# First stage of an attention-and-experts kernel: from one tile at a time to groups of four, with the expert biases moved to the experts

### What does this kernel compute?

```python
xn = _layernorm(x, axis=-1)
x  = x + attn(xn) + ffn(xn)

# attn: h = rmsnorm(xn) * norm_w;  u = h @ Win + b_in;  causal convolution of 4 taps
#       hc = einsum('bdr,drs->bds', hc, A) + u_t * Bv;  y = einsum('bds,ds->bd', hc, Cv)
#       return y @ Wout + b_out + xn

# ffn:
s = softmax(xn @ centroids.T + expert_biases)             # 16 scores per token
topk_vals, topk_idx = top_k(s, 2)
routed = sum_k topk_vals[k] * (xn @ Wr[topk_idx[k]].T + br[topk_idx[k]])
shared = (xn @ (Ws[0] + Ws[1]).T + bs[0] + bs[1]) / 2
return xn + routed + shared
```

### Which lines change?

The first stage works by groups of four tiles. One load and one store move four tiles, with three group buffers for X (RX = 3), three for the normalised rows (RN = 3) and two for the sums (RA = 2). The small operations of statistics, exponent, gates and places are done once for a group. The normalising moves from VectorE to ScalarE, four tiles ahead. The 16 score columns are appended to the shared experts' weights, so that one product gives both; transposes, shared product and projection have two PSUM buffers each. The scatters of a group follow each other on GpSimd, after the group's last places. The expert biases leave the first stage: in the second stage each expert tile's buffer is first filled with its expert's bias row, 128 times over, by a transfer, and VectorE adds the product to it. The channel constants move from GpSimd, behind the last scatter, to VectorE, in twelve parts between tiles of groups 1 to 6. The loops of the first stage are written out.

The core of the diff, with the removed lines of the first stage left out (they are in the listing above):

```diff
--- before.py
+++ after.py
+        psX = [pb(f"psX{q}", [P, 512]) for q in range(2)]
         psU = [pb(f"psU{q}", [P, DIN]) for q in range(2)]
+        psS = [pb(f"psS{q}", [P, 512]) for q in range(2)]
         psK = pb("psRank", [P, 512])
+        psB = pb("psBZ", [P, P])
...
+            def load(g):
+                sp.dma_start(X[:, g % RX, :, :], group(t["x"].tensor, g)).then_inc(s_x[g % RX], 16)
+            def store(g):
+                sp.wait_ge(s_acc, R * (g + 1))
+                sp.dma_start(group(partial, g), acc[:, g % RA, :, :]).then_inc(s_st[g % RA], 16)
...
+            for g in range(NGR):
+                store(g)
+                if g + RX < NGR:
+                    load(g + RX)
+                if g == TURN + 1:
+                    sp.wait_ge(s_chs, CHSTEPS)
+                    for dram, w in ((table, 0), (offsets, 1)):
+                        for x in range(2):
+                            sp.dma_start(bass.AP(dram, x * PG4 * P + T - 1, [[CG * P, NG], [P, PG4], [1, TAPS - 1]]),
...
+            def stats(g):
+                b = 1 + 6 * g
                 tt = nc.gpsimd.tensor_tensor
...
+            def scatter(g):
+                wait_apart(pool, s_pos, g + 1, s_passed)
+                for r in range(R):
+                    for k in range(TOPK):
+                        nc.gpsimd.indirect_dma_start(
+                            out=rows[:, :], out_offset=bass.IndirectOffsetOnAxis(ap=posu[:, g % RN, r, k:k + 1], axis=0),
+                            in_=XN[:, g % RN, r, :], in_offset=None).then_inc(s_scat[g % RN], 16)
+            stats(0)
+            stats(1)
+            for g in range(NGR):
+                if g + 2 < NGR:
+                    stats(g + 2)
+                if g >= 1:
+                    scatter(g - 1)
+            scatter(NGR - 1)
...
+            def normal(i):
+                g, r = i // R, i % R
+                act.wait_ge(s_rstd, g + 1)
+                if r == 0 and g >= RN:
+                    act.wait_ge(s_scat[g % RN], 16 * TOPK * R * (g // RN))
+                nc.scalar.activation(XN[:, g % RN, r, :], X[:, g % RX, r, :], ACT.Identity, scale=rstd[:, g % 2, r:r + 1],
+                                     bias=nmean[:, g % 2, r:r + 1]).then_inc(s_xn, 1)
+            def turned(i):
...
+            def exponents(g):
+                act.wait_ge(s_scm, g + 1)
+                nc.scalar.activation(ex[:], scm[:], ACT.Exp).then_inc(s_ex, 1)
...
+            for i in range(R):
+                normal(i)
+            turned(0)
...
+            for i in range(NT):
+                if i + 1 < NT:
+                    turned(i + 1)
+                if i + R < NT:
+                    normal(i + R)
+                if i % R == 1 and i > R:
+                    exponents(i // R - 1)
+                projected(i)
+                if i == R * TURN + 3:
+                    start_vectors()
...
+            def shared(i):
                 pe.wait_ge(s_XT, i + 1)
+                if i >= 2:
+                    pe.wait_ge(s_acc, i - 1)
                 for k in range(KD):
+                    last = nc.tensor.matmul(psS[i % 2][:, 0:D + NE], XT[:, i % 2, k, :], WS[:, k, :], start=(k == 0), stop=(k == KD - 1))
+                last.then_inc(s_psS, 1)
...
+            def ranks(g):
+                pe.wait_ge(s_mask, g + 1)
+                if g >= 1:
+                    pe.wait_ge(s_pos, g)
+                nc.tensor.matmul(psK[:, 0:(1 + R) * NE], ones[:], counts[:].rearrange("p r e -> p (r e)"), start=True, stop=False)
+                nc.tensor.matmul(psK[:, 0:R * NE], before16[:], mask[:, 2:2 + R, :].rearrange("p r e -> p (r e)"),
+                                 start=False, stop=True).then_inc(s_rank, 1)
+            transposes(0)
+            pe.wait_ge(s_prep, 1)
+            for i in range(NT):
+                shared(i)
+                if i + 1 < NT:
+                    transposes(i + 1)
+                project(i)
+                if i % R == 2 and i > R:
+                    ranks(i // R - 1)
+                if i == R * TURN + 3:
+                    pe.wait_ge(s_chs, CHSTEPS)
+                    nc.tensor.transpose(psB[:], bz[:].rearrange("p w c s -> p (w c s)"), ident[:]).then_inc(s_chT, 1)
+            ranks(NGR - 1)
...
+            def with_constant(g):
+                dve.wait_ge(s_xn, R * (g + 1))
+                tt(X[:, g % RX, :, :], X[:, g % RX, :, :], const[:].unsqueeze(1).to_broadcast([P, R, D]), ALU.add).then_inc(s_xc, 1)
+            def summed(g, r):
+                i = R * g + r
+                if r == 0 and g >= RA:
+                    dve.wait_ge(s_st[g % RA], 16 * (g // RA))
                 dve.wait_ge(s_psS, i + 1)
+                dve.wait_ge(s_xc, g + 1)
+                tt(acc[:, g % RA, r, :], psS[i % 2][:, 0:D], X[:, g % RX, r, :], ALU.add)
+                tt(sc[:, g % 2, r, 0:NE], psS[i % 2][:, D:D + NE], ebias[:], ALU.add).then_inc(s_acc, 1)
+            def top(g, r):
+                dve.wait_ge(s_acc, R * g + r + 1)
+                nc.vector.max(sc[:, g % 2, r, NE:SW], sc[:, g % 2, r, 0:NE]).then_inc(s_top, 1)
+            def experts(g, r):
+                wait_apart(dve, s_top, R * g + r + 1, s_passed)
+                nc.vector.max_index(idx8[:, g % 2, r, :], sc[:, g % 2, r, NE:SW], sc[:, g % 2, r, 0:NE]).then_inc(s_idx, 1)
+            def chosen(g):
+                mine = slice(R * g, R * (g + 1))
+                dve.wait_ge(s_idx, R * (g + 1))
+                nc.vector.tensor_copy(IDX[:, mine, :], idx8[:, g % 2, :, 0:TOPK]).then_inc(s_hot, 1)
+                tt(scm[:], sc[:, g % 2, :, 0:NE + TOPK], sc[:, g % 2, :, NE:NE + 1].to_broadcast([P, R, NE + TOPK]),
+                   ALU.subtract).then_inc(s_scm, 1)
+                dims = [P, R, TOPK, NE]
+                dve.wait_ge(s_hot, 3 * g + 1)
+                tt(hot[:], IDX[:, mine, :].unsqueeze(3).to_broadcast(dims),
+                   iota[:].unsqueeze(1).unsqueeze(1).to_broadcast(dims), ALU.is_equal).then_inc(s_hot, 1)
+            def counted(g):
+                if g >= 1:
+                    dve.wait_ge(s_rank, g)
+                dve.wait_ge(s_hot, 3 * g + 2)
+                tt(mask[:, 2:2 + R, :], hot[:, :, 0, :], hot[:, :, 1, :], ALU.add).then_inc(s_hot, 1)
+                dve.wait_ge(s_hot, 3 * g + 3)
+                tt(pairs[:, 2:2 + R, :], mask[:, 2:2 + R, :], mask[:, 1:1 + R, :], ALU.add).then_inc(s_gate, 1)
+                dve.wait_ge(s_gate, 3 * g + 1)
+                tt(counts[:, 1:1 + R, :], pairs[:, 2:2 + R, :], pairs[:, 0:R, :], ALU.add).then_inc(s_mask, 1)
+            def gates(g):
+                dve.wait_ge(s_ex, g + 1)
+                nc.vector.tensor_reduce(esum[:], ex[:, :, 0:NE], AX.X, ALU.add).then_inc(s_gate, 1)
+                dve.wait_ge(s_gate, 3 * g + 2)
+                nc.vector.reciprocal(rsum[:], esum[:]).then_inc(s_gate, 1)
+                dve.wait_ge(s_gate, 3 * g + 3)
+                tt(TOPV[:, R * g:R * (g + 1), :], ex[:, :, NE:NE + TOPK], rsum[:].unsqueeze(2).to_broadcast([P, R, TOPK]), ALU.mult)
+            def places(g):
+                mine = slice(R * g, R * (g + 1))
+                dims = [P, R, TOPK, NE]
+                dve.wait_ge(s_rank, g + 1)
+                if g >= 1:
+                    dve.wait_ge(s_place, 4 * g)
+                tt(place[:], psK[:, 0:R * NE].rearrange("p (r e) -> p r e", e=NE), nxt[:, g % 2, :].unsqueeze(1).to_broadcast([P, R, NE]),
+                   ALU.add).then_inc(s_place, 1)
+                tt(nxt[:, (g + 1) % 2, :], psK[:, R * NE:(1 + R) * NE], nxt[:, g % 2, :], ALU.add).then_inc(s_place, 1)
+                dve.wait_ge(s_place, 4 * g + 1)
+                tt(hotp[:], hot[:], place[:].unsqueeze(2).to_broadcast(dims), ALU.mult).then_inc(s_place, 1)
+                dve.wait_ge(s_place, 4 * g + 3)
+                nc.vector.tensor_reduce(PF[:, mine, :], hotp[:], AX.X, ALU.add).then_inc(s_place, 1)
+                dve.wait_ge(s_place, 4 * g + 4)
+                nc.vector.tensor_copy(posu[:, g % RN, :, :], PF[:, mine, :]).then_inc(s_pos, 1)
...
+            def step(g, r):
+                if r == 0:
+                    with_constant(g)
+                summed(g, r)
+                if g + 2 < NGR:
+                    moments(g + 2, r)
+                top(g, r)
+                if g + 2 < NGR:
+                    mean_var(g + 2, r)
+                experts(g, r)
+                if g >= 1:
+                    if r == 0:
+                        chosen(g - 1)
+                    if r == 1:
+                        counted(g - 1)
+                    if r == 2:
+                        gates(g - 1)
+                    if r == 3:
+                        places(g - 1)
+            for g in range(NGR):
+                for r in range(R):
+                    step(g, r)
+                    if 1 <= g <= 6 and r % 2 == 0:
+                        channels(2 * (g - 1) + r // 2)
...
+            def bias(h, u):
+                i = TPB * h + u
```

(163 more changed lines are left out.)

473 lines of the change are left out of this document (160 added, 313 removed).

### What did one profiled run look like?

How to read it: one execution, slowest core, us unless ns; L and a number is a source line. 1 busy time by engine, 2 the same in 40 slices (tenths; PEclk the granted TensorE clock), 3 DMA queues, 4 the chain that set the end, 5 groups by cost and what they waited for, 6 DMA issues and landing times. The chain is left out here.

```text
span 1303.0 us, 32257 instructions
## 1 busy us (share of the span) xinstructions
PE 1077.0 (83%) x8236; PEld 762.0 (58%) x8237; DVE 730.6 (56%) x2751; ACT 463.1 (36%) x1519; POOL 629.1 (48%) x869
## 2 busy tenths in 40 slices
PE   4888888788777049889889899993799999799897
PEld 2444444444444037667677676772677777587775
DVE  4666666666665247675674665760344445365554
ACT  3434444444443013223222222221133333176664
POOL 4656556666664612312312213213366565377776
PEclk9778889888887569999999999995599999799999
DMA  5222222222222155444444444547456655177776
GB/s 169 80 75 89 80 85 81 81 90 87 81 84 78 61 190 156 138 162 136 149 159 130 152 146 130 170 156 137 116 135 152 155 127 146 44 209 209 206 206 177
DMA packets 176296, 169.75 MB, mean 130 GB/s; under 512 B 69526, under 2 KB 150839, under 8 KB 175928
## 3 DMA queue, kind: packets, MB, share of 16 engines
q1 hardware_dynamic: 162200, 129.30, 33.9%
q0 software_dynamic: 12288, 33.57, 8.3%
q10 hardware_dynamic: 1760, 6.30, 1.3%
HBM read 90.45 MB, written 78.65 MB: 130 GB/s over the span
## 5 line engine op out<-in xcount | busy, mean ns | idle before, releaser
L1055 PE MATMUL psYE<-W,XTE 128*128 x576 | 165.4, 411 | 10.1 <-issue 4.3
L454 PE MATMUL psU<-WIN,XT 128*128 128x512 f32 x256 | 161.4, 766 | 0.0
L886 POOL TENSOR_TENSOR DT<-XR,own 128x512 f32<-128x512 f32 x80 | 84.4, 1055 | 139.1 <-ACT XR L922 139.1
L289 POOL DMA_INDIRECT rows<-XN,posu x128 | 127.8, 998 | 47.0 <-issue 34.1
L1593 POOL DMA_INDIRECT G<-results,pos x128 | 124.6, 973 | 39.6 <-issue 38.7
L1624 PE MATMUL psO<-WO,YT 128*128 128x256 f32 x512 | 124.7, 387 | 13.5 <-DVE O L1687 11.6
L1055 PEld LDWEIGHTS psYE<-W,XTE 128*128 128x128 f32 x576 | 101.2, 196 | 41.7 <-issue 31.0
L390 ACT ACTIVATE U<-psU,rrms 64x256 f32 (+1 forms) x256 | 119.2, 466 | 4.2 <-PE psU L454 1.7
L1624 PEld LDWEIGHTS psO<-WO,YT 128*128 128x128 f32 x512 | 92.9, 191 | 30.7 <-issue 17.8
L886 POOL TENSOR_TENSOR DT<-A1T,own 128x512 f32<-128x512 f32 x16 | 17.0, 1064 | 173.1 <-DVE Dsq L1018 133.2
L446 PE MATMUL psG<-CT,XT 128*128 128x16 f32 x256 | 39.1, 266 | 72.4 <-DVE gate L603 70.0
(11 more groups left out here) (190 smaller groups left out, 2256.4 us busy)
## 6 DMA issues: line engine op xcount, KB each, us to landing
XE<-rows SPq DMA_DIRECT2D x144, 128.0 KB, 2.0
results<-YE SPq DMA_DIRECT2D x144, 128.0 KB, 1.9
DL<-stash_d SPq DMA_DIRECT2D x16, 1024.0 KB, 5.7
stash_d<-Dsq SPq DMA_DIRECT2D x48, 256.0 KB, 2.0
X<-in_x SPq DMA_DIRECT2D x64, 128.0 KB, 2.1
partial<-acc SPq DMA_DIRECT2D x64, 128.0 KB, 2.2
TM<-responses SPq DMA_DIRECT2D x32, 256.0 KB, 6.2
R<-partial SPq DMA_DIRECT2D x62, 128.0 KB
```

What stands on the lines that cost most here:

```text
L289: nc.gpsimd.indirect_dma_start(out=rows[:, :], out_offset=bass.IndirectOffsetOnAxis(ap=posu[:, r, k:k + 1], axis=0), in_=XN[:, r, :], in_o ...
L454: last = nc.tensor.matmul(psU[q][:], XT[:, q, k, :], WIN[:, k, :], start=(k == 0), stop=(k == KD - 1))
L886: return eng.tensor_tensor(out.rearrange("p j (c s) -> p j c s", c=CG), compact.unsqueeze(2).to_broadcast([P, GB, CG, NST]), own[:].unsque ...
L1055: last = nc.tensor.matmul(psY[q][:], XTE[:, q, k, :], W[:, k, bass.ds(col, D)], start=(k == 0), stop=(k == KD - 1))
```

### What were the times without the change?

| | us |
|---|---|
| measured, median of 3 runs (lowest, highest) | 1311.28 (1306.48, 1315.68) |
| the profiled execution: its time, its span | 1305.13, 1303.0 |
| busy in the span: TensorE, VectorE, ScalarE, GpSimd | 1077.0, 730.6, 463.1, 629.1 |
| one tile at 206 to 211 us, TensorE: scores, projection, shared, bias product, transposes | 0.59, 1.88, 1.03, 0.69, 0.44 |
| the same tile, GpSimd: steps of the two scales | 0.18, 0.57, 0.22, 0.19, 0.19, 0.55 |
| the same tile, ScalarE: copy of the transposed tile; VectorE: sum of shared product and X | 0.38; 0.43 |
| last scatter of the first stage issued | 421.58 |
| channel constants on GpSimd, first and last operation | 422.57, 446.37 |
| first operation of the second stage on GpSimd | 462.54 |
| X load, from issue to landing | 2.1 |

### Did it help?

Run time went down by 2.6%.

| | before | after |
|---|---|---|
| measured, median (lowest, highest), us | 1310.94 (1306.48, 1315.68) | 1279.11 (1277.16, 1279.39) |
| span of the profiled execution, us | 1303.0 | 1277.5 |
| first operation of the second stage on GpSimd | 462.5 | 267.5 |
| expert tiles, first to last transpose on TensorE | 474.4 to 874.5 (400.1) | 279.2 to 835.8 (556.6) |
| from there to the end of the span | 428.5 | 441.7 |

The ratio of the two kernels' runs is 0.9738, with a 95% interval of 0.970 to 0.9776; the medians differ by 31.8 us, or 2.4%. The kernel is faster. The table shows that a small number is the difference of two large ones. The expert tiles start 195.2 us earlier. They then take 156.5 us longer, and what follows takes 13.2 us longer: 195.2 - 156.5 - 13.2 = 25.5 us, the difference of the spans.

A forecast was written before the change was run, and what follows sets the result against it. The prediction took a new loop through three row buffers to bound the first stage, at 26.5 us per group. It summed 1311 - 14 + 2 to about 1299 us and forecast 1297 us, range 1262 to 1326.

The forecast's parts named there:

- a gain of 14 us in the first stage: First stage: last scatter lands near 435 us, where the stage ended near 449 us before; 14 us saved.
- Old loop broken: First stage: the TensorE-VectorE loop, 5.70 us per tile at full clock, is broken; alone this gives about 4 us per tile.
- New loop through the row buffers: First stage: ScalarE's normalising waits for scatters of group g-2 to free one of three buffers; 26.5 us per group with restart.
- if the scatters do not stop ScalarE: First stage, alternative case: ScalarE is not held by the scatters, and the kernel takes about 1160 us; no separate chance given.
- Bias rows in the expert stage: Second stage: the bias rows add 18.9 MB of transfers, for which 2 us were allowed.
- Channel constants off the end of the stage: End of first stage: 24 us of channel constants after the last scatter are now hidden.
- Clock: First stage: TensorE idles some 10 us per group and restarts at the lower clock, put at 2 us per group.

### Why was the prediction right in its sign and wrong in two of its terms?

The forecast was 1297 us, from a gain of 14 us in the first stage and a loss of 2 us in the expert stage (which add up to 1299). Measured were 1279.11 us, a gain of 195.2 us up to the start of the expert tiles, and a loss of 156.5 us in them and 13.2 us behind them. Both terms were wrong by more than a factor of ten, and they hid each other. That the time lies inside the forecast range of 1262 to 1326 us, and that the sign was right, is luck.

**The main cause of the measured outcome.** The first stage fell from about 6.3 to 3.5 us per tile, so that the expert tiles started 195.2 us earlier. In the expert stage, SyncE, which issues its transfers, then ran out of time, and most of the gain went back. SyncE had two transfers per expert tile to start, one of them with an address read from a table: 1.85 us per tile. The change adds a third, again with a table address, and the three take 3.1 us; with the other transfers of a turn of 18 tiles that is an estimated 67 us, and the turn took 69.6 us instead of 50.0. Without the bias rows the kernel took 1109.86 us, and the stage 400.1 us as before. With the same rows issued from ScalarE, into buffers of their own, it took 1117.11 us, and the stage 402.1 us; with such buffers and the rows still issued by SyncE, 1264.64 us. So of the 169 us that the rows cost, 148 us are the time of SyncE to start them, 14 us went with the buffers, for a reason that stays open, and 7 us are left for all the rest.

**Old loop broken: right.** The prediction took the period of 5.70 us per tile for a loop through TensorE and VectorE, from the last gate of one tile to the scores of the next, held that the change breaks it, and gave 3.5 us of TensorE work per tile after the change, and some 4 us for all engines together. In the trace after, shared product follows shared product at 2.86 us where nothing waits, and a group of four takes 14.0 us, 3.5 us per tile. What sets it is GpSimd: eight scatters that start 1.27 us apart and 4.0 us of scales, almost without a pause. The two operations with a power take 1.0 us each on four columns, where they took 0.57 and 0.55 us on one, and in most groups one of the small operations, not always the same, takes 0.4 to 1.3 us instead of 0.2. So a group's scales cost 4.0 us and not the 2.7 us that were reckoned. This is read from the trace; no run takes the parts of the change in the first stage apart.

**New loop through the row buffers: the step that failed in the first stage.** The prediction held that ScalarE, at the first tile of each group, must wait until the scatters of the group two before the current one have landed, and priced a group at 26.5 us. That rule belongs to three row buffers. The kernel has four (RN = 4), which was misread. With four, the awaited scatters are one group older, and one trip round the loop is paid once in two groups: an estimated 25.5 / 2 = 12.8 us per group, less than GpSimd's 14, so it does not bind. ScalarE waited 26.3 us for scatters in the whole stage, and the last scatter was issued at 257.6 us, where the prediction put its landing near 435. The price of the loop itself was good: with three buffers and all else of the changed kernel kept, a group took 25.5 us, the last scatter was issued at 417.8 us and the kernel took 1435.26 us. The mistake was in a number read off the code, not in how the loop was followed. The prediction even named the way out, "if the scatters do not stop ScalarE, it takes about 1160 us instead"; the run with the bias rows on ScalarE's queue, where both harms are absent, gave 1117.11 us. Of the 43 us between them, 32 us would be the step from the 4 us per tile that were reckoned to the 3.5 us measured, over 64 tiles.

**Bias rows in the expert stage: the second step that failed.** The prediction counted the bytes of the bias rows (18.9 MB) and allowed 2 us. The bytes indeed cost almost nothing: with the rows issued from ScalarE's queue the DMA share rose from 0.45 to 0.65 and the rate from 145 to 191 GB/s, with the stage at its old length. What was not counted is the issuer. The figures for it were there in the trace of before: SyncE started a load 1.26 us after the store ahead of it and a store 0.6 us after the load, so one more transfer with an address from a table is 1.25 us, or 180 us over 144 tiles. Against that stands the room that SyncE had, 32 us of waits over the stage before. The estimate 180 - 32 is 148 us, of the 156.5 us measured; the rest stays open. With the table address replaced by a constant one, all else kept, the kernel took 1188.34 us, 91 us less; 0.65 us less on SyncE for each of 144 tiles would be 94 us.

**Channel constants off the end of the stage: right, and larger than priced.** The change computes the constants of the recurrence between the tiles instead of behind the last scatter. Before, the last scatter was issued at 421.58 us and the second stage's first operation on GpSimd came at 462.54, 41.0 us later; after, at 257.63 and 267.46 us, 9.8 us later. The prediction gave 24 us for this, and 31 us fell away. In the trace before, SyncE's four transfers of these constants (446.7 to 449.3 us) also stood behind them, and they too come earlier now; that they make up the other 7 us is not shown.

**Clock.** The prediction allowed 2 us per group for TensorE at its lower level after a pause. With three row buffers such pauses came, and the tile after one took 4.43 us and the next, at the full clock, 2.93: 1.5 us more. In the first stage of the changed kernel there are hardly pauses, and the granted clock rose from 0.87 to 0.96. In the starved expert stage it fell from 0.97 to 0.85 and came back to 0.98 with the bias rows issued from ScalarE's queue: here the clock followed the waits and was not their cause.

### What carries over to other kernels?

An engine's busy share on the page of the profile does not count the time that it takes to start transfers. Before adding one transfer per tile, read the starts on the issuing queue, take the interval where that queue works without a pause, and compare it, with all its other transfers, with the period of the stage; bytes and landing time say nothing about it, and deeper prefetch does not help an issuer that is behind. Where it is full, move the new transfers to a queue whose engine has room, or give them addresses that need not be read from a table. And when a loop closes over a ring of buffers, the number of buffers is the term that decides how many periods share one trip: read it twice.

### What did the runs show of the hardware that was not expected?

On SyncE a transfer with an address read from a table starts 1.25 us after the one before it; a store with a constant address starts 0.45 us after it, and one with an address worked out in a register 0.6 us. All these issues are shown as 0.33 to 0.36 us long. On ScalarE, which had room, 144 transfers with addresses from a table made the stage only 2 us longer than without them. GpSimd's power operation took 0.57 us on 128x1 and 1.04 us on 128x4 elements, while most additions and products beside it stayed at 0.18 to 0.20 us; in most groups one of them took 0.4 to 1.3 us, and why is not shown. One bias row of 1 KB read 128 times over landed in 3.3 us (median), where a tile of 128 different rows took 2.4 us.
